# Moving ScalarE's sums of chunk 0 and the rounding of the lower band within the period of an image

### What is the reference?

```python
s  = relu(einsum('oc,nchw->nohw', squeeze_w, gn(x, G=32)) + squeeze_b)
e1 = relu(einsum('oc,nchw->nohw', expand1x1_w, s) + expand1x1_b)
e3 = relu(conv3x3(s, expand3x3_w, padding=1) + expand3x3_b)
out = x + concatenate([e1, e3], axis=1)
```

### What was edited?

ScalarE's two sums over chunk 0's lower piece of the next image leave the end of the period before and stand in the second step of the following period. The rounding of the lower band's rows (`round_rows(·, 1)`, ScalarE) and its remainder (`s_split_low(·, 1)`, GpSimd) move from the first step to the end of the period before. On DVE, half of the statistics of chunk 1's lower piece moves from ahead of `base(i, 1)` to behind `add_even(i, 1)`, and the aggregation of chunks 1 and 2 behind `add_odd(i, 1)`. The start gets the rounding and the remainder of the first image's lower band.

```diff
@@ scalar, period
                 relu1(i, 1)
-                round_rows(i, 1)
                 relu3(i, 0, 0)
...
                 keep_diff(i, 1)
-                if i == 0:
-                    for n in range(2):
-                        statistic(1, 1, 1, n)
+                if has_next:
+                    statistic(i + 1, 1 - b, 1, 0)
                 relu1(i, 3)
                 store1(i, b, 0, 0)
                 relu3(i, 1, 0)
+                if has_next:
+                    statistic(i + 1, 1 - b, 1, 1)
...
                     round_planes(i + 1, 0, 1)
+                    round_rows(i + 1, 1)
                 store3(i, 2)
                 relu3(i, 3, 0)
-                if has_second:
-                    statistic(i + 2, b, 1, 0)
-                    statistic(i + 2, b, 1, 1)
@@ scalar, start
                 round_planes(0, 0, group)
+            round_rows(0, 1)
@@ gpsimd, period
                 low_lower(i, 1)
-                s_split_low(i, 1)
                 add1(i, b, 1)
...
                     s_split_low(i + 1, 0)
+                    s_split_low(i + 1, 1)
                 finish3(i, 3, 0)
@@ gpsimd, start
             s_split_low(0, 0)
+            s_split_low(0, 1)
@@ vector, period
                     statistics(i + 1, 1 - b, 1, 2, halves=(1,))
-                    statistics(i + 1, 1 - b, 1, 1)
+                    statistics(i + 1, 1 - b, 1, 1, halves=(0,))
                 base(i, 1)
                 add_even(i, 1)
                 if has_next:
+                    statistics(i + 1, 1 - b, 1, 1, halves=(1,))
+                add_odd(i, 1)
+                if has_next:
                     pieces_wait(i + 1, 2 * HALVES)
                     channel_statistics((1, 2))
-                add_odd(i, 1)
-                if has_next:
                     statistics(i + 1, 1 - b, 1, 3)
```

### What does the profiler show before the change?

The page is one execution under the profiler, slowest core; times in us unless marked ns, Lnnn a source line. Parts: engine busy times, 40 slices in busy tenths (PEclk is TensorE's granted clock), DMA queues, the critical chain, the costliest instruction groups (busy, mean ns, idle before and its releaser), DMA issues.

```text
span 1505.6 us, 34712 instructions
## 1 busy us (share of the span) xinstructions
PE 1451.1 (96%) x14080; PEld 1198.2 (80%) x14080; DVE 1075.6 (71%) x2120; ACT 1016.8 (68%) x1320; POOL 1179.4 (78%) x652
## 2 busy tenths in 40 slices
PE   5999999999999999999999999999999999999997
PEld 2787777887778877778877778877788777788777
DVE  6877667876667876668766678766687766687653
ACT  4667767677666677666777676776666776767754
POOL 3877789777788777797777897777987778977778
PEclk9999999999999999999999999999999999999999
DMA  9578787778877787877788877788777878777834
GB/s 318 205 245 306 295 315 255 257 268 312 309 282 253 258 301 284 325 261 256 258 309 301 303 254 256 281 301 321 267 256 256 307 288 320 257 255 264 318 151 193
DMA packets 140606, 414.80 MB, mean 276 GB/s; under 512 B 8608, under 2 KB 8992, under 8 KB 140448
## 3 DMA queue, kind: packets, MB, share of 16 engines
q1 hardware_dynamic: 70800, 207.05, 41.5%
q10 hardware_dynamic: 69648, 205.54, 34.2%
HBM read 207.03 MB, written 205.52 MB: 274 GB/s over the span
## 4 chain that ended last, share of the span: by engine, by line
PE 66%; DVE 24%; issue 5%; ACT 4%; SPq 1%; DMA 1%; ACTq 0%; DVEq 0%
PE squeeze L273 22%; PE odd L307 19%; PE even L307 11%; DVE pieces L686 9%; PE shared L307 7%; PE shared L326 4%; DVE stage L781 4%; DVE stage L801 4%; DVE stage L779 4%; ACT stage L493 2%; DVE stage L794 2%; ACT diff L470 1%; PE even L326 1%; PE squeeze L291 1%; DMA image<-expand_w_dram 1%
## 5 line engine op out<-in xcount | busy, mean ns | idle before, releaser
L633 POOL TENSOR_TENSOR stage<-stage,image 128x784 f32<-128x784 f32 x255 | 476.7, 1876 | 196.3 <-ACT stage L493 196.3
L625 POOL TENSOR_TENSOR image<-e_kept,image 128x784 f32<-128x784 f32 x256 | 479.9, 1887 | 71.5 <-ACT e_kept L485 71.5
L686 DVE BATCH_NORM_STATS2 pieces<-image 128x6 f32<-128x392 f32 x768 | 377.0, 554 | 9.8 <-DMA image<-x_dram 9.8
L273 PE MATMUL squeeze<-image,wsq 128*64 128x392 f32 x2048 | 343.5, 493 | 0.0
L493 ACT ACTIVATE stage<-stage,biases 128x784 f32<-128x784 f32 x255 | 237.8, 945 | 97.8 <-DVE stage L794 71.8
L307 PE MATMUL odd<-p_high,w_high 64*128 64x398 f32 x1536 | 272.9, 352 | 28.8 <-DVE stage L781 28.7
L273 PEld LDWEIGHTS squeeze<-image,wsq 128*64 128x64 f32 x2048 | 144.4, 137 | 178.1 <-issue 178.1
L307 PE MATMUL odd<-p_high,w_low 64*128 64x398 f32 x1536 | 263.8, 340 | 0.0
L307 PE MATMUL odd<-p_low,w_high 64*128 64x398 f32 x1536 | 263.4, 340 | 0.0
L485 ACT ACTIVATE e_kept<-shared,biases 128x784 f32<-128x784 f32 x160 | 146.5, 916 | 149.8 <-PE shared L326 85.3
L754 DVE TENSOR_TENSOR planes<-rows 128x392 f32<-128x392 f32 x64 | 39.3, 614 | 260.6 <-ACT rows L445 260.6
(11 more groups left out here) (82 smaller groups left out, 2363.2 us busy)
## 6 DMA issues: line engine op xcount, KB each, us to landing
image<-x_dram SPq DMA_DIRECT2D x256, 784.0 KB, 8.4
out_dram<-image ACTq DMA_DIRECT2D x128, 784.0 KB, 8.2
out_dram<-stage ACTq DMA_DIRECT2D x127, 784.0 KB, 8.7
image<-expand_w_dram SPq DMA_DIRECT2D x2, 576.0 KB, 11.2
out_dram<-stage ACTq DMA_DIRECT2D x2, 392.0 KB, 2.7
wsq_raw<-squeeze_w_dram SPq DMA_DIRECT2D x1, 128.0 KB, 12.9
image<-expand_w_dram SPq DMA_DIRECT2D x2, 64.0 KB, 12.7
averager<-group_mean_dram SPq DMA_DIRECT2D x1, 64.0 KB, 9.9
```

The lines of the kernel that those rows point to most:

```text
L273: last = pe.matmul(bank[h * S:(h + 1) * S, 0:QC], wsq[:, k, :], images[b][:, k, h, q * QC:(q + 1) * QC], start=k == 0, stop=k == KC - 1)
L625: pool.tensor_tensor(res, e1_kept[j % 2][:, :, :], res, ALU.add).then_inc(e1_out, 1)
L633: pool.tensor_tensor(rows_of, rows_of, x_rows, ALU.add).then_inc(e3_out, 1)
L686: dve.bn_stats(pieces[:, k - 1, 2 * q + h, :], images[b][:, k, h, q * QC:(q + 1) * QC]).then_inc(pieces_done, 1)
```

### How long did it take before?

| what | value |
|---|---|
| median of 3 runs | 1506.85 us (1506.84 to 1509.7) |
| profiled execution, its own time | 1507.34 us |
| its span in the trace | 1505.6 us |
| TensorE matmuls busy | 1451.1 us, 96% |
| GpSimd busy | 1179.4 us, 78% |
| DVE busy | 1075.6 us, 71% |
| ScalarE busy | 1016.8 us, 68% |
| granted TensorE clock | 0.998 |
| HBM traffic | 274 GB/s over the span |

### Faster or slower?

Slower: a run takes 0.76% more time than it did.

The changed kernel takes 1519.28 us (median of 4 runs, 1518.14 to 1521.22) against 1507.63 us before: ratio 1.0076, 95% interval 1.0059 to 1.0094. It is slower by 12 us (0.8%), where 40 us less was forecast.

A forecast was written before the change was run, and what follows sets the result against it. TensorE, busy 96% of the span, was taken as the bound; 1506.9 us minus 46 for the two waits per image plus 6 left over gave 1467 us, expected between 1459 and 1484, with 0.93 for faster.

The forecast's parts named there:

- waits twice per image for base: TensorE before the two lower planes, idle for DVE's base sums: 1.48 us per image, 46 us over 31 images.
- The second wait: TensorE's later wait per image for base, behind DVE's six statistics: cost 0.63 us; moving two away frees about 0.95 us.
- Base would start about 0.8 us earlier: DVE's base, first wait: without ScalarE's sums the copy should end near 733.0, leaving base waiting for the sum plane.
- the first wait: TensorE's earlier wait per image for base, said to come from ScalarE: 0.58 + 0.16 + 0.11 = 0.85 us.
- GpSimd has room: Moved work fits: GpSimd idled 6.36 us during the squeezes, ScalarE 2.60 us ahead of a second-step rectification.
- The way to the other side: ScalarE's second sum (1.79 us) delays the third step's difference; a tile waits 1.6 us per image: 1517 us; slower: 0.03.
- 0.1 us left per wait: Remainder allowed at each of TensorE's waits for base, since little is left over: 6 us in all.

### Why was the prediction wrong?

Forecast was 1467 us, a gain of 40 us; the change costs 12 us. The main cause: ScalarE's two sums had, by standing in front of the image's first rectification, kept GpSimd's first addition (`add1`, which waits for that rectification) out of the time of DVE's combine, the three operations on shifted rows that make the planes. With them gone, GpSimd starts 1.5 us sooner relative to DVE, and the last of the three, DVE's subtraction for the upper and lower planes, takes 2.67 us in place of 0.97. With GpSimd alone held back until that subtraction is over, and all else of the change kept, the kernel took 1472.5 us. So the collision costs 47 us.

Step by step:

- **TensorE is the bound, and waits twice per image for base, the two DVE operations that combine sum and difference ahead of the lower plane.** Right. With GpSimd held back until DVE's subtraction is over, both waits are off the list but for one in the first image, and the time falls by 35 us against the kernel before.
- **The second wait is DVE's own six statistics, and two fewer remove it.** Right in the mechanism, a little too large in the size: forecast was 0.63 us per image, less 0.1 left over; 0.47 us came back at that place, since the lower plane still starts just behind base and 0.15 us stay. With DVE's part alone the kernel took 1498.0 us, 10 us less than before.
- **Base would start about 0.8 us earlier, since ScalarE's copy of the difference comes earlier.** This is the step that failed. The copy did come earlier: it ended at 741.47, ahead of the sum plane's end at 742.20. But base began only at 743.85, 1.65 us after the sum plane's end where it had begun 0.84 us after it, because DVE was in the stretched subtraction until 742.98 and had two statistics to do after it. The prediction read from the trace of before that DVE was free 0.82 us ahead of base, and took this to stay; but there the sums had kept GpSimd idle beside DVE's combine. It added up each engine by itself, and had no term for one holding the other. With ScalarE's sums alone moved, the subtraction took 2.67 us, the first wait 1.36 us and the kernel 1531.3 us.
- **GpSimd has room.** True of its sum and beside the point: the question was not whether its work fits, but when it now starts and what DVE is doing then.
- **The way to the other side** was ScalarE's second sum, which would hold back the copy of the third step's difference and with it the bank that a tile of TensorE needs, at 1517 us. The measured 1519 us came close to that by chance: TensorE's list of waits has no entry for that bank.
- **0.1 us left per wait.** Not far off: with the collision taken away the pairs around each of the two lower planes lose 0.15 us each, which by 31 images is 9 us instead of 6. This accounts for much of the distance from 1467 to 1472.5 us.

In balance, per image: the first wait cost 0.85 us and now costs 1.36 + 0.16 + 0.11 = 1.63, the second gave back 0.47, which makes 0.31 us, and a period, the time from one image's squeezes to the next, did grow from 45.80 to 46.11 us. The 30 periods behind the first make 9.5 of the 12 us. The first is 4.3 us longer: there the remainder moved to the start and `add1` hold two of DVE's three operations (0.55 to 2.19 and 0.56 to 2.25 us), and TensorE waits 3.43 us. The end is 1.8 us shorter.

The Trainium skill, page "SBUF — State Buffer", section "Who interferes with whom", states that a DVE instruction with two SBUF inputs contends with a GpSimd instruction that reads SBUF. The Trainium skill states on the same page, section "SBUF: two separate sides", that of the two the one that starts first has the shared ports for its whole length, while "the other fully blocks". The trace agrees: the subtraction reads two views of `rows`, and its 2.67 us are the wait until GpSimd's addition ends plus 0.84 us of its own. The Trainium skill states in the first of these sections that a DVE instruction with at most one SBUF input does not contend with GpSimd, outside the two-port modes; the trace agrees here as well, as the last section shows.

What stays open: whether a GpSimd instruction that only writes would leave DVE alone was not tried, and why the end of the run is 1.8 us shorter was not followed up.

### What carries over to other kernels?

Before an engine off the critical path is made to start earlier, list what the others do in the window that it moves into: for every DVE operation with both operands in SBUF, ask where GpSimd's operations will lie. A duration read from a trace holds only for the neighbours that it had there. A block of work that looks like a mere delay may be what keeps two engines apart; if it has to go, keep the order with a cheap wait on the engine that has slack, here GpSimd, which with the wait stands idle for 2.13 us per image at this place, as it had for 2.29 us before the change; this gave 47 us of the whole.

### What did the runs show of the hardware?

The time for which one of the two engines is held isn't drawn as a wait: it lengthens the instruction's bar (0.97 to 2.67 us on DVE, 1.88 to 2.62 on GpSimd), so a list of idle times doesn't find it. The busy time of an engine at an unchanged count of instructions does, here 48.8 us on DVE. The two sides take turns in the order in which they start, and the loss can repeat: in the run with an added GpSimd addition two of the three operations of DVE's combine were held, one after the other (0.56 to 1.86 and 0.97 to 2.66 us).

Not all of DVE's work is affected. In the changed kernel, DVE's sum of a PSUM bank and the stage, and its statistics of one SBUF tensor, ran beside GpSimd's operations of 744.67 to 748.07 without growing:

```profile
745.60 0.96 DVE L794 TENSOR_TENSOR stage<-even,stage 128x784 f32<-128x784 f32 x1
746.48 1.96 DVE L686 BATCH_NORM_STATS2 pieces<-image 128x6 f32<-128x392 f32 x4
```

That is 0.49 us for a statistic, as in the kernel before, where six take 2.90 us.
